# Weight preparation moved into the mixer's block: no barrier, the input first, the input projection's weights in four column pieces

**Profiler page.** One profiled execution on the slowest core, in us unless ns is written; L12 is line 12 of the kernel. 1 busy time (PEld: TensorE's weight loads), 2 busy tenths in 40 slices (PEclk: granted clock), 3 DMA queues, 4 the chain that ended last, 5 costly groups with the idle time before them and its releaser, 6 DMA issues. The chain is left out here.

```text
span 1327.7 us, 27660 instructions
## 1 busy us (share of the span) xinstructions
PE 1185.0 (89%) x8420; PEld 1061.5 (80%) x8420; DVE 943.1 (71%) x3214; ACT 913.1 (69%) x2013; POOL 928.9 (70%) x1153
## 2 busy tenths in 40 slices
PE   1899999999999999999999998399889989998960
PEld 1778888888888888888888887299888988898960
DVE  3788988989989989989989886444434343443884
ACT  2688998988988988988989886334534343443553
POOL 1578887777777778778778777256666666663586
PEclk9899999999999999999999998599999999999985
DMA  3801011011011010110110100257676767664575
GB/s 123 293 9 33 28 41 44 28 47 36 28 47 36 30 53 28 32 51 28 39 44 28 33 30 23 94 159 179 149 172 158 171 158 176 162 152 109 172 225 166
DMA packets 113927, 119.91 MB, mean 90 GB/s; under 512 B 20880, under 2 KB 100048, under 8 KB 113872
## 3 DMA queue, kind: packets, MB, share of 16 engines
q1 hardware_dynamic: 99536, 96.16, 23.1%
q0 software_dynamic: 14336, 23.08, 9.3%
HBM read 70.63 MB, written 48.56 MB: 90 GB/s over the span
## 5 line engine op out<-in xcount | busy, mean ns | idle before, releaser
L1108 POOL TENSOR_TENSOR mamba_arena<-mamba_arena 128x512 f32<-128x512 f32 (+2 forms) x384 | 379.3, 998 | 149.5 <-DVE mamba_arena L862 118.5
L862 DVE TENSOR_TENSOR mamba_arena<-bank,mamba_arena 128x512 f32<-128x512 f32 (+2 forms) x352 | 168.1, 490 | 36.5 <-POOL mamba_arena L1108 14.3
L502 PE MATMUL bank<-identity,mamba_arena 128*128 128x128 f32 x704 | 110.7, 277 | 28.8 <-ACT mamba_arena L713 27.1
L502 PEld LDWEIGHTS bank<-identity,mamba_arena 128*128 128x128 f32 x704 | 86.4, 146 | 49.5 <-ACT mamba_arena L713 28.7
L1469 PE MATMUL bank<-xt_hi,wsgu_hi 128*128 128x256 f32 x384 | 114.4, 298 | 8.0 <-DVE xt_lo L1845 2.7
L1469 PE MATMUL bank<-xt_lo,wsgu_hi 128*128 128x256 f32 x384 | 109.6, 286 | 0.0
L1469 PE MATMUL bank<-xt_hi,wsgu_lo 128*128 128x256 f32 x384 | 109.6, 286 | 0.0
L709 ACT ACTIVATE mamba_arena<-bank 128x512 f32<-128x512 f32 x192 | 100.2, 539 | 9.8 <-PE bank L502 7.3
L1469 PEld LDWEIGHTS bank<-xt_hi,wsgu_hi 128*128 128x128 f32 x384 | 74.0, 193 | 9.9 <-DVE xt_lo L1845 3.3
L862 DVE TENSOR_TENSOR mamba_arena<-bank_s,mamba_arena 128x1024 f32<-128x1024 f32 x64 | 78.4, 1225 | 4.5 <-ACT bank_s L723 2.8
L713 ACT ACTIVATE mamba_arena<-x_all,mamba_arena 128x256 f32 (+1 forms) x128 | 69.4, 595 | 11.0 <-DVE mamba_arena L862 11.0
(11 more groups left out here) (384 smaller groups left out, 4356.5 us busy)
## 6 DMA issues: line engine op xcount, KB each, us to landing
experts_arena<-in_egu SPq DMA_DIRECT2D x64, 256.0 KB, 3.7
routed_sum<-zeros SPq DMA_DIRECT2D x1, 8320.0 KB, 29.3
x_all<-in_x SPq DMA_DIRECT2D x32, 256.0 KB, 2.8
token_table<-mamba_arena SPq DMA_DIRECT2D x64, 128.0 KB, 1.7
normed_transposed<-mamba_arena SPq DMA_DIRECT2D x32, 256.0 KB, 2.0
experts_arena<-normed_transposed SPq DMA_DIRECT2D x32, 256.0 KB, 3.6
experts_arena<-in_edown SPq DMA_DIRECT2D x64, 128.0 KB, 3.1
experts_arena<-routed_sum SPq DMA_DIRECT2D x32, 256.0 KB, 3.8
```

Source lines behind the costliest of these rows:

```text
L502: return nc.tensor.transpose(out, in_, identity[:, :])
L862: return nc.vector.tensor_tensor(out, a, b, op)
L1108: return nc.gpsimd.tensor_tensor(out, a, b, op)
```

**Old kernel.**

| | us |
|---|---|
| median of 3 runs (lowest, highest) | 1321.91 (1321.75, 1323.96) |
| the profiled execution's own time | 1329.72 |
| its span in the profile | 1327.7 |
| TensorE busy in the span | 1185.0 (89%) |
| VectorE busy | 943.1 (71%) |
| ScalarE busy | 913.1 (69%) |
| GpSimd busy | 928.9 (70%) |

**Computes.**

```python
def reference(X, W_in, conv_w, conv_b, dt_bias, A_log, D, norm_w, W_out, gate_w, ...):
    # X is (2, 4096, 256); the mixer: 8 heads of 64, state 128, 4 taps
    x = X
    x = x + layernorm(mamba2(layernorm(x), W_in, conv_w, conv_b, dt_bias, A_log, D, norm_w, W_out))
    x = x + layernorm(moe(layernorm(x), gate_w, ...))      # 64 experts, top 8, capacity 128, and a shared expert
    return x

def mamba2(X, W_in, ...):
    zxbcdt = X @ W_in.T                                    # 1288 columns: z 512, x 512, B 128, C 128, dt 8
    xBC = silu(causal_conv(xBC, conv_w) + conv_b)
    dt = softplus(dt + dt_bias);  A = -exp(A_log)
    # per token t:  h = h * exp(dt_t A) + (dt_t x_t) B_t ;  y_t = h C_t
    y = (y + D * x) * silu(z)
    y = y * rsqrt(mean(y * y) + 1e-5) * norm_w
    return y @ W_out.T
```

**Patch.** The preparation block and its barrier go, and its work joins the mixer's block. The sync engine's list begins with the first step's input, then the input projection's weights in four column pieces, then taps and time-step constants, then the inputs of steps 1 and 2, then the late weights (output projection, its norm, skip, router), then those of the shared expert. ScalarE and VectorE split the four pieces inside step 0, between that step's own operations. The late weights are scaled in step 1. Constants for the decay products, and the clearing of the state, stand on VectorE inside step 0. The split of the shared expert's weights begins in step 1 in place of step 0 on ScalarE (step 2 in place of 1 on GpSimd), with two pieces in the last of the steps. Nothing else differs.

```diff
-        with nc.Block() as block:
-            @block.gpsimd
-            def _(pool):
-                for m, v in ((identity, 0.0), (upto, 1.0), (beyond, 1.0), (ones, 1.0), (minus_half, -0.5)):
-                    nc.gpsimd.memset(m[:, :], v).then_inc(s_mem, 1)
-                pool.wait_ge(s_mem, 5)
...
-            @block.vector
-            def _(dve):
-                nc.vector.memset(zeros[:, :], 0.0)
-                for half_of in (xnt_hi, xnt_lo):
-                    nc.vector.memset(plain(half_of[:, :, :, 0:HALO]), 0.0)
...
-                dve.wait_ge(s_wraw, 16 * 8)
-                nc.vector.tensor_copy(w_gate[:, :, NE], w_sgate)
-                for k in range(KI):
-                    nc.vector.tensor_scalar(w_out[:, k, :], w_out[:, k, :], norm_w[:, k, :], None, ALU.mult)
-                dve.wait_ge(s_high, 1)
-                nc.vector.tensor_tensor(w_in_lo[:, :, :], w_in_raw, plain(w_in_hi[:, :, :]), ALU.subtract)
-                dve.wait_ge(s_alog, 1)
-                nc.vector.tensor_scalar(a_neg, a_neg, -1.0, None, ALU.mult).then_inc(s_prep, 1)
-
-            @block.scalar
-            def _(act):
-                act.wait_ge(s_wraw, 16 * 8)
-                nc.scalar.activation(a_neg, a_neg, ACT.Exp).then_inc(s_alog, 1)
-                act.wait_ge(s_wload, 16 * 4)
-                nc.scalar.activation(w_in_hi[:, :, :], w_in_raw, ACT.Copy).then_inc(s_high, 1)
-
-            @block.sync
-            def _(sp_):
-                sp_.dma_start(w_out, w_out_d.rearrange("(k p) m -> p k m", p=P)).then_inc(s_wraw, 16)
...
-                sp_.dma_start(w_in_raw, w_in_d.rearrange("(k p) e -> p k e", p=P)).then_inc(s_wload, 16)
-                sp_.dma_start(w_gate[:, :, 0:NE], gate_d.rearrange("(k p) e -> p k e", p=P)).then_inc(s_wload, 16)
-                sp_.dma_start(w_sgate, sgate_d).then_inc(s_wraw, 16)
+
+
+        W_PIECES = (slice(DI + NH, DI + NH + 2 * P), slice(0, ZA + NH), slice(DI + NH + 2 * P, E_IN), slice(ZA + NH, DI + NH))
...
-        end_phase()
...
-                for j in range(AHEAD):
+                load(0)
+                for piece, loaded in zip(W_PIECES, s_raw):
+                    eng.dma_start(w_in_raw[:, :, piece], w_in_d.rearrange("(k p) e -> p k e", p=P)[:, :, piece]).then_inc(loaded, 16)
+                eng.dma_start(conv_w, conv_w_d).then_inc(s_taps, 16)
+                eng.dma_start(conv_b, conv_b_d.rearrange("p (c one) -> p c one", one=1)).then_inc(s_taps, 16)
+                for b in range(NB):
+                    eng.dma_start(a_neg[:, b, :], a_log_d.partition_broadcast(P)).then_inc(s_dt, 16)
+                    eng.dma_start(dt_bias[:, b, :], dt_bias_d.partition_broadcast(P)).then_inc(s_dt, 16)
+                for j in range(1, AHEAD):
+                    eng.wait_ge(x_loaded, 16 * j)
                     load(j)
-                    eng.wait_ge(x_loaded, 16 * (j + 1))
+                eng.dma_start(w_out, w_out_d.rearrange("(k p) m -> p k m", p=P)).then_inc(s_late, 16)
+                eng.dma_start(norm_w, norm_w_d.rearrange("p (k one) -> p k one", one=1)).then_inc(s_late, 16)
+                eng.dma_start(d_skip, d_d.partition_broadcast(P)).then_inc(s_late, 16)
+                eng.dma_start(w_gate[:, :, 0:NE], gate_d.rearrange("(k p) e -> p k e", p=P)).then_inc(s_late, 16)
+                eng.dma_start(w_sgate, sgate_d).then_inc(s_late, 16)
+                eng.wait_ge(x_loaded, 16 * AHEAD)
 
                 eng.dma_start(wsgu_raw, sgu_d.rearrange("(k p) f -> p k f", p=P)).then_inc(wsgu_loaded, 16)
                 eng.dma_start(wsdown_raw, sdown_d.rearrange("(k p) f -> p k f", p=P)).then_inc(wsdown_loaded, 16)
+                eng.wait_ge(s_zero, 1)
...
+                        if is_number(i) and i == 0:
+                            eng.wait_ge(s_low, 1)
...
+                            eng.wait_ge(s_prep, 2)
...
+                    if is_number(i) and i == 0:
+                        eng.wait_ge(s_raw[0], 16)
+                        nc.scalar.activation(w_in_hi[:, :, W_PIECES[0]], w_in_raw[:, :, W_PIECES[0]], ACT.Copy).then_inc(s_high, 1)
                     if real(j0):
                         eng.wait_ge(xn_turned, j0 + 1)
                         copy(xnt_hi[:, :, :, HALO:], bank[3][:, :].rearrange("p (k b t) -> p k b t", k=KD, b=NB)).then_inc(xnt_high_ready, 1)
...
+                    if is_number(i) and i == 0:
+                        eng.wait_ge(s_raw[1], 16)
+                        nc.scalar.activation(w_in_hi[:, :, W_PIECES[1]], w_in_raw[:, :, W_PIECES[1]], ACT.Copy).then_inc(s_high, 1)
+                    if is_number(i) and i == 0:
+                        eng.wait_ge(s_raw[2], 16)
+                        nc.scalar.activation(w_in_hi[:, :, W_PIECES[2]], w_in_raw[:, :, W_PIECES[2]], ACT.Copy).then_inc(s_high, 1)
+                    if is_number(i) and i == 0:
+                        eng.wait_ge(s_taps, 16 * 2)
...
-                    if is_number(i) and i < 6:
-                        if i == 0:
+                    if is_number(i) and 0 < i < 6:
+                        if i == 1:
                             eng.wait_ge(wsgu_loaded, 16)
                             eng.wait_ge(wsdown_loaded, 16)
-                        copy(shared_piece(wsgu_hi, wsdown_hi, i), shared_piece(wsgu_raw, wsdown_raw, i)).then_inc(shared_high, 1)
+                        for c in (i - 1,) if i < 5 else (i - 1, i):
+                            copy(shared_piece(wsgu_hi, wsdown_hi, c), shared_piece(wsgu_raw, wsdown_raw, c)).then_inc(shared_high, 1)
+                    if is_number(i) and i == 0:
+                        eng.wait_ge(s_dt, 16 * 2 * NB)
+                        nc.scalar.activation(a_neg, a_neg, ACT.Exp).then_inc(s_alog, 1)
+                    if is_number(i) and i == 0:
+                        eng.wait_ge(s_raw[3], 16)
+                        nc.scalar.activation(w_in_hi[:, :, W_PIECES[3]], w_in_raw[:, :, W_PIECES[3]], ACT.Copy).then_inc(s_high, 1)
...
+                for half_of in (xnt_hi, xnt_lo):
+                    nc.vector.memset(plain(half_of[:, :, :, 0:HALO]), 0.0)
+                nc.vector.memset(zeros[:, :], 0.0).then_inc(s_zero, 1)
...
+                        eng.wait_ge(s_made, 8)
+                        nc.vector.tensor_copy(upto_bf[:, :], upto[:, :])
+                        nc.vector.tensor_reduce(head_of[:, :], identity[:, :].rearrange("p (m h) -> p h m", h=HEADS), AX.X, ALU.add).then_inc(s_kinds, 1)
+                        nc.vector.tensor_reduce(eights, identity[:, :].rearrange("p (m i) -> p m i", i=8), AX.X, ALU.add).then_inc(s_kinds, 1)
...
+                        eng.wait_ge(s_kinds, 2)
+                        nc.vector.tensor_reduce(row_kind[:, :], eights.rearrange("p (m d) -> p d m", d=2), AX.X, ALU.add).then_inc(s_kinds, 1)
+                        nc.vector.tensor_reduce(fours.rearrange("p (m d) -> p m d", d=2), eights.rearrange("p (m k d) -> p m d k", k=2, d=2), AX.X, ALU.add).then_inc(s_kinds, 1)
+                        eng.wait_ge(s_kinds, 4)
+                        nc.vector.tensor_reduce(row_bank[:, :, :].rearrange("p q d -> p (q d)"), fours.rearrange("p (b c) -> p c b", b=NB), AX.X, ALU.add).then_inc(s_kinds, 1)
+                        nc.vector.tensor_scalar(minus_fixed[:, :], row_kind[:, 1:2], -1.0, None, ALU.mult).then_inc(s_kinds, 1)
+                        eng.wait_ge(s_made, 10)
+                        nc.vector.tensor_scalar(row_pair[HALF:P], row_pair[HALF:P], -float(HALF), None, ALU.add).then_inc(s_kinds, 1)
+                    if is_number(i) and i == 0:
+                        eng.wait_ge(s_high, 1)
+                        nc.vector.tensor_tensor(w_in_lo[:, :, W_PIECES[0]], w_in_raw[:, :, W_PIECES[0]], plain(w_in_hi[:, :, W_PIECES[0]]), ALU.subtract).then_inc(s_low, 1)
                     if real(j0):
                         eng.wait_ge(xnt_high_ready, j0 + 1)
                         tt(xnt_lo[:, :, :, HALO:], bank[3][:, :].rearrange("p (k b t) -> p k b t", k=KD, b=NB), plain(xnt_hi[:, :, :, HALO:]), ALU.subtract).then_inc(xnt_ready, 1)
+                    if is_number(i) and i == 0:
+                        eng.wait_ge(s_high, 2)
+                        nc.vector.tensor_tensor(w_in_lo[:, :, W_PIECES[1]], w_in_raw[:, :, W_PIECES[1]], plain(w_in_hi[:, :, W_PIECES[1]]), ALU.subtract).then_inc(s_low, 1)
+                    if is_number(i) and i == 0:
+                        eng.wait_ge(s_high, 3)
+                        nc.vector.tensor_tensor(w_in_lo[:, :, W_PIECES[2]], w_in_raw[:, :, W_PIECES[2]], plain(w_in_hi[:, :, W_PIECES[2]]), ALU.subtract).then_inc(s_low, 1)
...
+                    if is_number(i) and i == 1:
+                        eng.wait_ge(s_late, 16 * 5)
+                        nc.vector.tensor_copy(w_gate[:, :, NE], w_sgate)
+                        for k in range(KI):
+                            last = nc.vector.tensor_scalar(w_out[:, k, :], w_out[:, k, :], norm_w[:, k, :], None, ALU.mult)
+                        last.then_inc(s_prep, 1)
...
```

(36 more changed lines are left out.)

61 lines of the change are left out of this document (23 added, 38 removed).

**After the run.** Change in run time: -1.0%.

The changed kernel takes 1309.47 us, median of 4 runs (1309.36 to 1310.14), against 1321.83 us for the kernel before (median of 4, 1320.78 to 1323.96): a ratio of 0.9897, 95% interval 0.9881 to 0.9914. By the two medians alone it is 12.4 us less, or 0.9906 of the time before. It is faster, as forecast; the gain is 5.1 us smaller than the forecast's 17.5, and the time lies 0.5 us above the upper end of its range. The profiled execution of the changed kernel took 1309.56 us, with a span of 1307.8.

The account below looks back on a forecast made before the run. It took the late start (first projection at 28.25 us) of a mixer that is a full pipeline, TensorE busy 29.55 of 30 us, as the bound. 18.0 + 2.0 - 2.5 = 17.5 us gained gives 1304.4 us, between 1301 and 1309.

Parts of the forecast that it names:

- The mechanism: Mixer's start: input issued at about 0.8 us in place of 19.21; the full pipeline carries the start's gain to the end.
- the forecast of the first projection: Step 0: input's chain alone allows about 9.8 us, plus 0.5 for the split; start near 10.3, a gain of 18.0.
- The rival: Start: pieces and inputs share transfers badly, projection still at 28, splits (5.17 us) in series; about 1327 us; slower given 0.03.
- the small sum behind it: Steps 0 and 1, behind the 18.0 us start gain: plus 2.0 us on ScalarE, minus 2.5 us on VectorE.
- The VectorE term: Decay constants and state clearing ahead of step 0's last convolutions, output weights' scaling in step 1: about 2.5 us lost together.
- ScalarE no longer waiting in step 0: Step 0, ahead of the time steps' chain: the 2.88 us stand for the shared expert's weights goes, about 2 us gained.

**Why the prediction was right in its direction, and 5 us too high in the gain.**

The mechanism was right. The forecast was that the first projection starts 18.0 us earlier once the preparation and its barrier no longer stand ahead of it, and that a full pipeline carries this to the end. The kernel before did nothing of the mixer until its preparation and a barrier had passed, then loaded the first input, and its first projection began at 28.25 us. With the preparation inside the mixer's block the first projection begins at 9.94 us. The mixer is a full pipeline, TensorE busy 29.4 of 30 us, and the lead that stood at its step 7 still stood at step 31, its last. That lead, 14.7 us there against one profile of the kernel before and 12.15 against another, is the main cause of the measured 12.4 us, and the forecast of the first projection (10.3) was right to 0.4 us. The input's early load is the small part of it: the kernel before with that alone projected 1.6 to 3.3 us earlier and measured the same time (ratio 0.9990, 0.9979 to 1.0001). The rival, that transfers would hold up pieces and input until 28 us, did not come about: all pieces had landed before 9 us.

The step that failed is the small sum behind it: 2.0 us gained in step 0 by ScalarE, 2.5 us lost on VectorE, 0.5 us given back in all. Against the first profile of the kernel before, 3.7 us were given back by step 7: 0.34 in step 0, 2.63 in step 1, 0.80 in step 6, less 0.1 between. The VectorE term was the one most wrong.

- Scaling of the output weights in step 1. The forecast had it inside its 2.5 us, without a price of its own. In the old preparation the four operations took 1.14 us; here they took 3.28 us with a small copy, because GpSimd worked at the same time. Two of the four waited for a GpSimd operation to end (1.21 and 1.38 us in place of 0.34), TensorE stood 2.4 us for the convolutions behind them, and step 1 became 2.63 us longer. Moved to where GpSimd was idle, the four took 1.13 us, even with a transfer of 387 GB/s beside them, and step 1 shrank to 24.05 us. With additions given to GpSimd beside them in the old preparation, they took 2.52 us there. So the cause is shown: these scalings and GpSimd's operations could not run side by side. The Trainium skill says this in "SBUF — State Buffer", section "SBUF: two separate sides", of GpSimd and of VectorE operations that use two ports or have two inputs in on-chip memory: one pair of ports goes to whichever starts first; these times agree.
- ScalarE no longer waiting in step 0. That wait of 2.88 us for the shared expert's weights is gone, as forecast, and the chain of the time steps begins 5.33 us after the first projection in place of 7.01, 1.7 us sooner. But it reaches its last split 9.68 us after the first projection, against 10.38 before, a gain of 0.7 us and not 2.0. Some 0.6 us went among ScalarE's next operations, with a wait of 0.33 us for a projection, and 0.4 us where VectorE first had the last piece's low part and the decay rates to do. The part of the change that moves the shared expert's split out of step 0 was needed all the same: with it put back, ScalarE stood 8.8 us and the kernel took 1318.9 us, against 1313.9 for the changed kernel on the same chip.
- Decay constants and the clearing of the state, 2.57 us on VectorE ahead of the last convolutions of step 0. The split of the decay sums came 13.21 us after the first projection against 12.35 before, though the chain ahead of it had gained 0.7, so some 1.5 us of the 2.57 were felt. With these alone moved to idle places, step 0 took 25.38 us in place of 27.21; but TensorE's clock then fell in step 1, which took 30.40 us in place of 26.49, and the kernel measured 1312.8 us, a ratio of 0.9925 (0.9906 to 0.9943), no gain.
- The doubled last piece of the shared expert's split, 0.80 us in step 6, was not in the sum at all. With one piece a step it was gone in both runs that had it so (24.58 us in place of 25.37).

The base was also a little off. The profile that the forecast read had the weights landing in 7.4 us; a second profile of the same kernel had 5.8, its first projection at 26.56 and a shorter step 0. Against that one the lead is 16.6 us at the start and 12.15 at the last step, near the 12.4 timed. The changed kernel did not show this spread (9.94 and 9.93 us in two profiles); its first projection no longer waits for the last weight. So about 1.7 us of the forecast's start were a slow landing in one execution, and 3.7 to 4.5 us were the price inside steps 0 to 6, against 0.5 in the sum.

A version with scaling, constants and shared expert's split moved to places where their engines stood idle kept 4.4 us more to the last step and took 1305.5 us, a ratio of 0.9860 (0.9838 to 0.9881) against 0.9919 (0.9894 to 0.9944) for the changed kernel on the same chip.

What stays open: what lies behind the mixer's last step differs by some us between executions of the same kernel, and from kernel to kernel. With the scaling moved alone, the steps gained 1.7 us and the mixer's end only 0.2; TensorE's clock was at its lower level for a first 10.2 us of the drain, the stretch behind the last step's start in which engines go idle, in place of 6.8. Over all profiles the longer low stretch goes with an end that is about 1 us longer, and the changed kernel had the short one where two profiles of the kernel before had the long one. So about 1 us of its gain came at the mixer's end, which the forecast did not reckon with. That the clock causes it, and why it falls so, was not tried.

**What to carry to other kernels.**

Work moved from a preparation into a running pipeline is priced by what runs beside it in its new place, not by its duration in the old: for VectorE look at GpSimd's timeline at that very time. What was held here were scalings of 128x256 numbers and a long subtraction; a convolution beside GpSimd was not. Move it into a wait of its own engine, and then check who waits for the engine next. Read a gain at the start from marks in every step, because a lead is given back in single steps, and profile the old kernel twice, since the load that the barrier waited for landed in 7.4 us in one execution and in 5.8 in the other.

**What the runs showed of the hardware that was not expected.**

VectorE and GpSimd held each other up for whole operations: a scaling of 0.34 us took up to 1.38 us behind an operation on GpSimd, and an addition of 0.71 us on GpSimd took 3.31 us behind a long subtraction on VectorE, while a transfer at 387 GB/s beside the same scaling cost nothing.

A small wait was followed by a low clock in one run and not in another. With the constants moved alone, the same wait of 2.4 us in step 1 was followed by 10.2 us at a granted clock of 0.50 (1.2 GHz), and step 1 took 30.40 us; in the changed kernel the clock stayed at 1.00 (2.4 GHz) there and step 1 took 26.49. Ahead of that, TensorE had been busy 11.14 of 13.5 us in the one and 11.51 of 12.5 us in the other (30.4 to 43.9 and 31.5 to 44.0).
